# Start of a two-layer AdaLN kernel: loads in order of need, batch 0's shift and scale made on all partitions by TensorE, first norm in place, table loads issued by GpSimd

### What is the reference?

```python
mod = (_silu(L0_c) @ L0_wmod).reshape(L0_c.shape[0], 6, 1, -1)   # c (4, 256), wmod (256, 1536)
sa, ca, ga, sb, cb, gb = (mod[:, 0], mod[:, 1], mod[:, 2], mod[:, 3], mod[:, 4], mod[:, 5])
ga = (2 * (ga >= 0) - 1) * jnp.maximum(jnp.abs(ga), 0.25)
gb = (2 * (gb >= 0) - 1) * jnp.maximum(jnp.abs(gb), 0.25)
h = _layernorm(x, axis=-1) * (1 + ca) + sa
x = x + ga * _L0_attn_ref(h, ...)      # Q, K, V = h @ W.T + b; scores / sqrt(dh); conv over heads; softmax; @ V; @ Wo.T + bo
h = _layernorm(x, axis=-1) * (1 + cb) + sb
x = x + gb * _L0_ffn_ref(h, L0_ffn_W_fc, L0_ffn_W_proj)
mod = (_silu(L1_c) @ L1_wmod).reshape(L1_c.shape[0], 6, 1, -1)
...
```

### Which lines change?

SyncE issues all loads but the tables, c first, then the first third of the first wmod, x of batch 0, the weights of q, k and v, the rest of both wmod, and the other weights. The staging tiles move to `arena`. ScalarE broadcasts silu of c of batch 0 over 128 columns, TensorE multiplies it with the first third of wmod, so that shift and scale of batch 0 come out on all partitions. The first norm of every batch is made in place in X. The 27 table loads are issued by GpSimd behind its constants. VectorE's work on the modulation row comes after the first norm.

```diff
@@ -126,11 +126,6 @@
         Hn = sb("Hn", [P, T, E])
         hT = sb("hT", [P, C, S])
 
-        c_rows = X[0:B, 0:2, :]
-        silu_rows = X[0:B, 2:4, :]
-        mod_rows = MOD[0:B, :, :, :].rearrange("b l m e -> b l (m e)")
-        mod_tmp = Hn[0:B, 0:4, :].rearrange("b (l i) e -> b l i e", l=2)
-        mod_tmp2 = Hn[0:B, 4:8, :].rearrange("b (l i) e -> b l i e", l=2)
         stats = sb("stats", [P, T, 6])
         mv = sb("mv", [P, T, 2])
         std = sb("std", [P, T])
@@ -181,14 +176,20 @@
 
         MODA = MOD[:, :, :, :].rearrange("p l m e -> p (l m) e")[:, 0:2 * (B + 1), :].rearrange(
             "p (b m) e -> p b m e", m=2)
-        h0 = at(8, T, E)
+        h0 = X
+        mod_rows = at(8, 2, NMOD)[0:B]
+        mod_tmp = at(32, 2, 2, E)[0:B]
+        mod_tmp2 = at(36, 2, 2, E)[0:B]
         levels = spike_levels(STEPS, BETA, THRESHOLD)
 
 
-        stage_sq = [at(2 * i, C, E) for i in range(9)]
-        stage_fc = at(18, FC, E)
-        stage_proj = hT[:, :, :]
-        stage_mod = [at(26 + 12 * l, C, NMOD) for l in range(2)]
+        stage_sq = [at(2 * i, C, E, space=arena) for i in range(9)]
+        stage_fc = at(18, FC, E, space=arena)
+        stage_proj = at(26, C, F, space=arena)
+        stage_mod = [at(34 + 12 * l, C, NMOD, space=arena) for l in range(2)]
+        c_rows = at(58, 2, E, space=arena)[0:B]
+        silu_rows = at(60, 2, E, space=arena)[0:B]
+        silu_wide = KV[1]
 
         QT = at(0, C, S)
         V = at(8, T, E)
@@ -289,6 +290,12 @@
         s_load = sem("s_load")
         s_table = sem("s_table")
         s_loadm = sem("s_loadm")
+        s_loadc = sem("s_loadc")
+        s_load_first = sem("s_load_first")
+        s_load_qkv = sem("s_load_qkv")
+        s_silu_wide = sem("s_silu_wide")
+        s_first_ps = sem("s_first_ps")
+        s_first_shift = sem("s_first_shift")
         s_wt_ps = sem("s_wt_ps")
         s_wt_sb = sem("s_wt_sb")
         s_silu_c = sem("s_silu_c")
@@ -398,7 +405,7 @@
         s_half = sem("s_half")
         s_fin = sem("s_fin")
 
-        NLOAD = 9 + 2 + 1
+        NLOAD = 6 + 2 + 1
         NTABLE = 2 + 8 + 1 + H0
         square_weights = [(Wq0, WqT0, None), (Wk0, WkT0, None), (Wv0, WvT0, None), (Wo0, WoT0, None),
                           (Wq1, WqkvuT1, 0), (Wk1, WqkvuT1, 1), (Wv1, WqkvuT1, 2), (Wu1, WqkvuT1, 3),
@@ -436,8 +443,19 @@
         @block.sync
         def _(sp):
 
+            mod_src = [w.rearrange("(c p) n -> p c n", p=P) for w in (wmod0, wmod1)]
+            for l, c in enumerate((c0, c1)):
+                sp.dma_start(c_rows[:, l, :], c).then_inc(s_loadc, 16)
+            sp.dma_start(stage_mod[0][:, :, 0:2 * E], mod_src[0][:, :, 0:2 * E]).then_inc(s_load_first, 16)
+            for g in range(G):
+                sp.dma_start(X[:, g * TG:(g + 1) * TG, :],
+                             x_dram[0, :, g * TG:(g + 1) * TG, :]).then_inc(s_x, 16)
             for i, (w, _, _) in enumerate(square_weights):
-                sp.dma_start(stage_sq[i], w.rearrange("(o p) i -> p o i", p=P)).then_inc(s_load, 16)
+                sp.dma_start(stage_sq[i], w.rearrange("(o p) i -> p o i", p=P)
+                             ).then_inc(s_load_qkv if i < 3 else s_load, 16)
+                if i == 2:
+                    sp.dma_start(stage_mod[0][:, :, 2 * E:NMOD], mod_src[0][:, :, 2 * E:NMOD]).then_inc(s_loadm, 16)
+                    sp.dma_start(stage_mod[1], mod_src[1]).then_inc(s_loadm, 16)
             sp.dma_start(stage_fc, W_fc.rearrange("(o p) i -> p o i", p=P)).then_inc(s_load, 16)
             sp.dma_start(stage_proj, W_proj.rearrange("(o p) i -> p o i", p=P)).then_inc(s_load, 16)
             sp.dma_start(Wg_sb[:, :, :], Wg.rearrange("(c p) x -> p c x", p=P)).then_inc(s_load, 16)
@@ -464,7 +482,7 @@
 
             def attention_batch(b):
 
-                sp.wait_ge(s_h0, 2 * (b + 1))
+                sp.wait_ge(s_hT0_ps, (b + 1) * G * C)
                 for g in range(G):
                     load_batch((b + 1) % B, g)
                 for t in range(b * TILES, (b + 1) * TILES):
@@ -530,10 +548,7 @@
             for l in range(2):
                 sp.dma_start(mod_rows_dram[l], mod_rows[:, l, :]).then_inc(s_modst, 16)
             sp.wait_ge(s_modst, 32)
-            sp.wait_ge(s_wt_sb, len(wt_banks))
-            for g in range(G):
-                load_batch(0, g)
-            for b in range(B + 1):
+            for b in range(1, B + 1):
                 sp.dma_start(MODA[:, b, :, :].rearrange("p m e -> p (m e)"),
                              mod_rows_dram[0, b % B, 0:2 * E].partition_broadcast(P)).then_inc(s_moda, 16)
             sp.wait_ge(s_ident, 1)
@@ -578,10 +593,6 @@
 
         @block.gpsimd
         def _(pool):
-            pool.dma_start(c_rows[:, 0, :], c0).then_inc(s_loadm, 16)
-            pool.dma_start(c_rows[:, 1, :], c1).then_inc(s_loadm, 16)
-            pool.dma_start(stage_mod[0], wmod0.rearrange("(c p) n -> p c n", p=P)).then_inc(s_loadm, 16)
-            pool.dma_start(stage_mod[1], wmod1.rearrange("(c p) n -> p c n", p=P)).then_inc(s_loadm, 16)
             nc.gpsimd.memset(ident[:, :], 0.0)
             nc.gpsimd.memset(causal[:, :], 1.0)
             nc.gpsimd.memset(blank, 0.0)
@@ -603,6 +614,18 @@
             for i in range(2):
                 nc.gpsimd.memset(V_head[i][:, :, 0:1], 1.0)
             nc.gpsimd.drain()
+
+            pool.dma_start(bq_col[:, :], bq0.rearrange("(c p) -> p c", p=P), allow_slow_non_contiguous=True).then_inc(s_table, 16)
+            pool.dma_start(bk_col[:, :], bk0.rearrange("(c p) -> p c", p=P), allow_slow_non_contiguous=True).then_inc(s_table, 16)
+            for dst, src in ((bv_row[:, :], bv0), (bo0_row[:, :], bo0), (bo1_row[:, :], bo1), (scale_row[:, :], scale1),
+                             (bqkvu_row[:, 0:E], bq1), (bqkvu_row[:, E:2 * E], bk1),
+                             (bqkvu_row[:, 2 * E:3 * E], bv1), (bqkvu_row[:, 3 * E:4 * E], bu1)):
+                pool.dma_start(dst, src.partition_broadcast(P)).then_inc(s_table, 16)
+            pool.dma_start(convb_row[:, :], conv_b.partition_broadcast(P)).then_inc(s_table, 16)
+            for i in range(H0):
+                rows = slice(D0 * (i % 8), D0 * (i % 8) + D0)
+                pool.dma_start(filt[rows, i // 8, :, :],
+                             conv_w[:, i, :].partition_broadcast(D0)).then_inc(s_table, 16)
 
             def tick(m):
 
@@ -742,7 +765,24 @@
                     last = nc.tensor.transpose(wide[0][:, k * B:(k + 1) * B], silu_rows[:, l, c * P:(c + 1) * P],
                                                ident[0:B, 0:B])
             last.then_inc(s_silu_ps, 1)
-            pe.wait_ge(s_loadm, 64)
+            pe.wait_ge(s_silu_wide, 1)
+            pe.wait_ge(s_load_first, 16)
+            for c in range(C):
+                last = mm(wide[0], silu_wide[:, c, :], stage_mod[0][:, c, 0:2 * E], start=(c == 0), stop=(c == C - 1))
+            last.then_inc(s_first_ps, 1)
+
+            def transpose_weights(banks):
+
+                for i in banks:
+                    if i >= 4:
+                        pe.wait_ge(s_wt_sb, i - 3)
+                    for k, blk in enumerate(wt_banks[i][0]):
+                        last = nc.tensor.transpose(bank[i % 4][:, k * P:(k + 1) * P], blk, ident[:, :])
+                    last.then_inc(s_wt_ps, 1)
+
+            pe.wait_ge(s_load_qkv, 48)
+            transpose_weights(range(3))
+            pe.wait_ge(s_loadm, 32)
             pe.wait_ge(s_silu_sb, 1)
             for l in range(2):
                 if l == 1:
@@ -755,12 +795,8 @@
 
 
             pe.wait_ge(s_load, 16 * NLOAD)
-            for i, (blocks, _) in enumerate(wt_banks):
-                if i >= 4:
-                    pe.wait_ge(s_wt_sb, i - 3)
-                for k, blk in enumerate(blocks):
-                    last = nc.tensor.transpose(bank[i % 4][:, k * P:(k + 1) * P], blk, ident[:, :])
-                last.then_inc(s_wt_ps, 1)
+            transpose_weights(range(3, len(wt_banks)))
+            pe.wait_ge(s_wt_sb, len(wt_banks))
 
             def transpose_first(seen, g):
 
@@ -1154,30 +1190,23 @@
                 return nc.scalar.activation(dst, src, ACT.Copy)
 
 
-            act.dma_start(bq_col[:, :], bq0.rearrange("(c p) -> p c", p=P), allow_slow_non_contiguous=True).then_inc(s_table, 16)
-            act.dma_start(bk_col[:, :], bk0.rearrange("(c p) -> p c", p=P), allow_slow_non_contiguous=True).then_inc(s_table, 16)
-            for dst, src in ((bv_row[:, :], bv0), (bo0_row[:, :], bo0), (bo1_row[:, :], bo1), (scale_row[:, :], scale1),
-                             (bqkvu_row[:, 0:E], bq1), (bqkvu_row[:, E:2 * E], bk1),
-                             (bqkvu_row[:, 2 * E:3 * E], bv1), (bqkvu_row[:, 3 * E:4 * E], bu1)):
-                act.dma_start(dst, src.partition_broadcast(P)).then_inc(s_table, 16)
-            act.dma_start(convb_row[:, :], conv_b.partition_broadcast(P)).then_inc(s_table, 16)
-            for i in range(H0):
```

(92 more changed lines are left out.)

### What did one profiled run look like?

How to read it: one execution, slowest core, us unless ns; L and a number is a source line. 1 busy time by engine, 2 the same in 40 slices (tenths; PEclk the granted TensorE clock), 3 DMA queues, 4 the chain that set the end, 5 groups by cost and what they waited for, 6 DMA issues and landing times.

```text
span 3324.2 us, 59913 instructions
## 1 busy us (share of the span) xinstructions
PE 2855.0 (86%) x20532; PEld 2209.7 (66%) x20532; DVE 2387.2 (72%) x4087; ACT 1995.5 (60%) x2643; POOL 1985.3 (60%) x1340
## 2 busy tenths in 40 slices
PE   3999998999998999998999996888899886499980
PEld 1677776777776777776777774456566554499980
DVE  2788787788888787887888886476667766355544
ACT  2677775777775777775777774433434443366651
POOL 0688883788883788882888881111120213577766
PEclk8999999999999999999999998899999997699995
DMA  4699999799998798886788987000110001677754
GB/s 146 115 190 184 179 189 169 147 191 181 179 191 175 143 175 144 151 148 133 127 153 141 153 153 184 7 14 12 38 45 33 32 7 39 215 231 230 228 170 146
DMA packets 1219682, 455.87 MB, mean 137 GB/s; under 512 B 1081520, under 2 KB 1192888, under 8 KB 1219392
## 3 DMA queue, kind: packets, MB, share of 16 engines
q1 hardware_dynamic: 1206448, 431.12, 62.5%
q0 software_dynamic: 6752, 19.94, 1.8%
q10 hardware_dynamic: 6192, 1.11, 0.2%
HBM read 114.63 MB, written 68.99 MB: 55 GB/s over the span
## 4 chain that ended last, share of the span: by engine, by line
POOLq 34%; PE 25%; issue 16%; POOL 14%; DVE 5%; ACT 3%; DMA 1%; DVEq 1%; SPq 1%; ACTq 0%
POOLq L627 17%; POOLq L622 11%; POOL work L621 5%; POOL split L633 5%; POOLq L640 4%; PE pv_bank L904 3%; PE score_c L916 2%; PE pv_bank L961 2%; PE score_c L978 2%; POOL work L726 1%; PE pv_bank L1057 1%; PE score_b L1058 1%; PE pv_bank L1059 1%; PE score_b L1057 1%; PE score_b L1059 1%
## 5 line engine op out<-in xcount | busy, mean ns | idle before, releaser
L808 PE MATMUL score_a<-split 128*128 128x512 f32 x2064 | 529.9, 407 | 66.8 <-DVE work L1627 35.1
L808 PE MATMUL score_b<-split 128*128 128x512 f32 x2064 | 514.9, 398 | 35.7 <-DVE work L1627 23.8
L808 PE MATMUL score_c<-split 128*128 128x512 f32 x2016 | 503.6, 398 | 29.1 <-DVE work L1627 17.6
L621 POOL TENSOR_SCALAR work<-work,filt_h 128x1024 f32<-128x1024 f32 x180 | 512.4, 2847 | 10.2 <-issue 10.2
L808 PEld LDWEIGHTS score_a<-split 128*128 128x128 f32 x2064 | 383.6, 193 | 151.2 <-DVE work L1627 39.8
L808 PEld LDWEIGHTS score_b<-split 128*128 128x128 f32 x2064 | 374.9, 188 | 112.9 <-DVE work L1627 26.7
L808 PEld LDWEIGHTS score_c<-split 128*128 128x128 f32 x2016 | 365.8, 188 | 104.0 <-DVE work L1627 19.6
L675 POOL TENSOR_TENSOR work<-work,bqkvu_row 128x1024 f32<-128x1024 f32 x32 | 77.5, 2423 | 598.3 <-ACT work L1154 598.3
L823 PEld LDWEIGHTS pv_bank<-V_head,arena 128*128 128x128 f16 x4096 | 227.5, 96 | 135.8 <-issue 130.4
L623 POOL TENSOR_TENSOR hT<-hT,work 128x1024 f32<-128x1024 f32 x128 | 306.7, 2396 | 14.1
L1617 DVE SCALAR_TENSOR_TENSOR exp_bias<-neg_max,convb_row 128x1 f32<-128x1 f32 x512 | 255.5, 499 | 49.7 <-issue 16.1
(11 more groups left out here) (299 smaller groups left out, 6689.7 us busy)
## 6 DMA issues: line engine op xcount, KB each, us to landing
work<-in_L_ffn_W_dram SPq DMA_DIRECT2D x117, 512.0 KB, 4.6
routed_rows_scratch<-KV SPq DMA_DIRECT2D x288, 128.0 KB, 2.7
work<-routed_rows_scratch SPq DMA_DIRECT2D x39, 256.0 KB, 4.1
expert_rows_scratch<-work SPq DMA_DIRECT2D x39, 256.0 KB, 4.1
arena<-work SPq DMA_TRANSPOSE x512, 4.4
X<-in_L_attn_query_dram SPq DMA_DIRECT2D x10, 512.0 KB, 6.7
heads_scratch<-work SPq DMA_DIRECT2D x4, 1024.0 KB, 5.4
arena<-heads_scratch SPq DMA_DIRECT2D x8, 512.0 KB, 3.9
```

The costliest lines, as they stand in the source:

```text
L621: nc.gpsimd.tensor_scalar(tap, K_raw[:, c, t:t + S], filt_h[i][:, c, t:t + 1], None, ALU.mult)
L808: last = mm(scores[lt % 3][:, ks], w[:, c, q], k[i][:, c, ks], start=(c == 0 and w is Q_hi and k is Kt_hi), stop=(c == C - 1 and w is Q_lo))
```

### How long did it take before?

| | |
|---|---|
| time, median of 3 | 3345.09 us |
| profiled execution | 3326.01 us, span 3324.2 us |
| PE, DVE, ACT, POOL busy | 86%, 72%, 60%, 60% |
| DMA | 455.87 MB, mean 137 GB/s |
| chain that ended last, by engine | POOLq 34%, PE 25%, issue 16%, POOL 14%, DVE 5% |

### What was expected?

The prediction took the serial start, bound by TensorE's own row, to set the time: first projection at 53 instead of 80.56 us, 27 us less, with 35 or 22 less in side cases. It forecast 3320 us, 3306 to 3335.

### What happened to the run time?

Faster: a run takes 1.5% less time than it did.

The changed kernel took 3291.3 us, the median of 4 executions (3288.53 to 3303.35), and the kernel before 3343.2 us (4 executions): a ratio of 0.985, with a 95% interval of 0.982 to 0.988. The forecast was 3320 us, 3306 to 3335.

A forecast was written before the change was run, and what follows sets the result against it.

The forecast's parts named there:

- likeliest case: Start of the kernel: identity at 21.96 us as before, TensorE's own row sets the start, ending at 53, 27 us less.
- The loads' side case: Start, if the identity comes early: loads bind until 34 us, then 8 and 3 give 45, 35 us less.
- likeliest sum: TensorE's start: three banks to 29 us, modulation matmuls 13 to 42, fourteen banks to 50, transposes 3 to 53.
- The tables: GpSimd's 27 table transfers before the first features: 0.94 us each from 23.4 to 49, plus 8.7: 58, 22 us less.
- The fear that each would take 3 us: GpSimd's table transfers: 27 at 3 us end at about 104, plus 8.7, kernel 3377 us; slower given 0.04.
- moves everything behind it: Behind the start: projections and attention unchanged, in-place norm costs nothing, so the start, 27 us less, shifts all the rest.

### Why was the prediction right in direction and too small in size?

**The main cause is the shorter start.** Before, the first projection matmul started at 80.56 us, after the change at 49.46 us. Undoing parts of the change gives a scale. The time follows the first projection in each kernel (medians, against the first projection at 80.7 us and the 3338.5 us of the kernel before; each time has a standard error of 2 to 3 us):

| kernel | first projection, earlier by | time, less by |
|---|---|---|
| changed kernel | 49.5 and 50.1 us: 31 us | 40.6 us |
| norm in its own tile again | 49.5: 31 us | 39.4 us |
| tables issued by ScalarE again | 58.6: 22 us | 30.0 us |
| shift and scale through DRAM again | 64.4: 16 us | 19.8 us |
| before, with c and wmod issued by SyncE | 77.5: 3 us | 1.3 us |

**What the change took off the path.** Two things held the start, one behind the other. First, ScalarE had to issue 27 table loads before its first work, to 31.26 us, and silu came at 32.55; after the change it came at 2.76. With only these loads put back on ScalarE, the first projection came 8.5 us later and the kernel took 6.7 us more. Second, the modulation row was stored, loaded wide and only then used by the norm, while TensorE idled 21.22 us; with only that put back, TensorE idled 15.67 us for the normed rows, the first projection came 14.3 us later (64.4 for 50.1) and the kernel took 16.9 us more. The forecast named the second. Of the first it counted only GpSimd's late identity, and not that ScalarE's issues held silu. It put the shorter start at 27 us, and it was 31.

**The identity.** The forecast kept GpSimd's identity at 21.96 us in its likeliest case, and made an early one a side case. It came at 1.69 us. Before, GpSimd stood still for 16.97 us ahead of the identity, behind four transfers that it had issued itself: with these issued by SyncE in the kernel before, and nothing else changed, the identity came at 1.68 us. That alone moved the first projection by 3 us and gained nothing measurable (3337.22 us against 3333.96, ratio 0.999 to 1.003), since silu still waited for ScalarE's issues. Only with both free did TensorE get to work at 3.5 us.

**The loads' side case left out a term.** For an early identity the forecast let the loads bind until 34 us and added 8 us of weight banks and 3 of transposes: 45. But the modulation matmuls also stand behind the loads. They began at 26.49, when the last wmod landed, and took 13.4 us, the banks 7.7 and the transposes 2.0: 49.5. So in the forecast's likeliest sum (modulation from 29 us, 13 us of it, 8 of banks, 3 of transposes: 53) the 13 and 8 were near. The modulation was put 2.5 us too late, and the transposes took 2 us for 3, since TensorE came to them from work, at the full granted clock (1.00 over 47.5 to 49.5 us), and no longer from idling (0.50 over 68 to 80 us before).

**The tables.** The forecast feared that GpSimd would take 0.94 us for each of the 27 table loads, from 23.4 us on, with the last table there at 58. GpSimd started them at 4.03, issued the sixteen filter loads in 8.97 us (0.56 each), and the filter was in use at 28.66, 19 us before ScalarE had copied the last weight bank (47.5). The fear that each would take 3 us fell as well.

**The in-place norm.** It was taken to cost nothing, and no cost or gain shows: with the norm in a tile of its own again the kernel took 3299.12 us against 3301.81, a difference below its standard error of 4.

**The step that failed** is the last one, that the start "moves everything behind it" and nothing more, so that 27 us less at the start is 27 us less in all. The start itself was mis-sized by 4 us (31.1 for 27), because the identity was kept at 21.96 and came at 1.69. What lies behind the first projection was put at nothing, and there the executions show 9.7 us more: 40.8 us between the means of 10 and 52 executions, less 31.1, with a standard error of 2.8. From the 3320 forecast to the 3291.3 measured the way is so, in medians: 6.6 us because the kernel before is 3338.5 us and not 3345.09; 6 us from the start; 9.5 us behind it; and 6.6 us of luck in the four executions of the first comparison.

**What the 9.7 us are stays open.** They aren't found in the traces: behind the first projection there are 3243.6 and 3246.2 us in two traces of the kernel before, and 3252.1 and 3256.6 in two of the changed one. Both profiled executions of the kernel before were 12 and 10 us shorter than its median over all executions, both of the changed kernel 5 and 11 us longer than its own, so the traces are no typical pair. Scatter alone is an unlikely answer. If each kernel's first projection is taken from its trace, the time less that is 3250.3 us in the mean of 30 executions of the changed kernel and the three kernels with one part of it undone, and 3257.8 in the mean of 64 of the kernel before and of its variant with c and wmod issued by SyncE: 7.6 us apart, with a standard error of 1.7. What those four kernels share beside the early start, such as staging tiles in another place and another order of the loads, was not undone. The in-place norm is hardly the cause, since undoing it did not make the kernel slower. The range also made too little of the scatter, which is 8 us from one execution to the next.

### What carries over to other kernels?

Look at what an engine does before its first work: transfers that it issues count as time even though the profile shows it idle for "issue". Here a queue of small table loads held silu, and with it everything, to 31 us. Where a small result takes a trip through DRAM only to be spread over partitions, a matmul with a broadcast operand (3.75 us here, 0.41 us for the broadcast) saves the trip (16.9 us of the whole time here). And when a forecast counts on a few tens of microseconds in a kernel of 3,300, take the scatter of single executions into the range, measure the kernel before often enough to know its median, and size each side case by the whole queue behind it.

### What did the runs show of the hardware?

- The same sixteen filter loads (12-byte pieces, 3 KB each) took ScalarE 20.69, 19.31 and 22.45 us to issue in three kernels, and GpSimd 8.97 us. The Trainium skill, "DMA: Bandwidth & Descriptors", section "Issuing engine by pattern", calls the path of SyncE and ScalarE generally faster than GpSimd's. These rows don't agree as far as the issuer's own time goes; from issue to landing a filter load took 8.7 us in the median from ScalarE before and 10.6 us from GpSimd. Nor is the issue time that of these loads alone: ScalarE's first table issues took 0.5 us each, and with many loads in flight SyncE was held 6.47 us at a single weight load in the changed kernel. ScalarE's filter loads with nothing else in flight were not run. Its section "Issuing engines are not separate DMA queues" calls the time to initiate a transfer usually small against the transfer. For one filter load that holds here (1.29 us of issue, 8.7 us to landing), but 27 of them kept ScalarE from its first work until 31 us.
- After its own four transfers GpSimd's next operation behind a drain (an instruction of the program, `nc.gpsimd.drain()`) came after 16.97 and 17.81 us of idling in two traces of the kernel before, and after 0.29 us without them. What it waits for in that time isn't shown by the traces.
- Batch to batch, the same instructions take 482.7 to 502.0 us in the eight traces, and within one trace they differ by up to 14 us, so a single trace can't show a gain of a few microseconds behind the start.
